# Attention A: softmax weights evicted straight from PSUM, projections spread over the group, main causal mask added by VectorE

**Trace summary.** One profiled execution on the slowest core, in us unless ns is written; L12 is line 12 of the kernel. 1 busy time (PEld: TensorE's weight loads), 2 busy tenths in 40 slices (PEclk: granted clock), 3 DMA queues, 4 the chain that ended last, 5 costly groups with the idle time before them and its releaser, 6 DMA issues.

```text
span 1199.8 us, 15946 instructions; the slowest of 8 cores (1188.4 to 1199.8 us)
## 1 busy us (share of the span) xinstructions
PE 1086.2 (91%) x5560; PEld 825.2 (69%) x5560; DVE 871.5 (73%) x1554; ACT 609.1 (51%) x1193; POOL 328.4 (27%) x167
## 2 busy tenths in 40 slices
PE   2989999999989989999989998787998999999958
PEld 2856766766766766766766775555886788887747
DVE  7746996997997897887898889985367324745852
ACT  4415665675676676666667578774112101215710
POOL 2112530540440450350351321464023000012510
PEclk9989989989999999998999999888998999998979
DMA  6043042042042142142132034333520202214200
GB/s 212 18 97 86 1 121 73 10 121 70 13 115 59 29 116 52 36 111 56 37 94 71 21 67 109 89 125 95 188 71 1 70 1 95 81 53 104 68 0 36
DMA packets 32334, 86.09 MB, mean 72 GB/s; under 512 B 10462, under 2 KB 11518, under 8 KB 32254
## 3 DMA queue, kind: packets, MB, share of 16 engines
q1 hardware_dynamic: 31966, 84.03, 25.5%
q0 software_dynamic: 288, 1.05, 0.2%
HBM read 47.09 MB, written 10.44 MB: 48 GB/s over the span
## 4 chain that ended last, share of the span: by engine, by line
PE 68%; DVE 20%; POOL 4%; issue 3%; ACT 3%; DMA 2%; SPq 1%; ACTq 0%; DVEq 0%; POOLq 0%
PE banks L1046 18%; PE banks L1775 13%; PE banks L705 7%; DVE prob_lo L686 6%; DVE m_part L605 5%; PE banks L576 4%; PE banks L642 3%; PE banks L444 2%; PE banks L787 2%; PE banks L2009 2%; PE banks L1765 2%; PE banks L2114 2%; PE banks L1199 2%; DVE y L730 1%; PE banks L2083 1%
## 5 line engine op out<-in xcount | busy, mean ns | idle before, releaser
L686 DVE TENSOR_TENSOR prob_lo<-prob,prob_hi 128x512 fp32r<-128x512 f32 x357 | 307.7, 862 | 4.4 <-ACT prob_hi L665 3.7
L665 ACT CAST prob_hi<-prob 128x512 fp32r<-128x512 f32 (+3 forms) x384 | 197.0, 513 | 199.2 <-PE banks L705 194.5
L605 DVE TENSOR_REDUCE m_part<-banks 128x1 f32<-128x512 f32 (+3 forms) x384 | 209.5, 548 | 87.4 <-PE banks L579 60.2
L655 ACT ACTIVATE prob<-banks 128x512 f32<-128x512 f32 (+3 forms) x384 | 187.2, 487 | 21.9 <-DVE prob_lo L686 19.3
L576 PE MATMUL banks<-kst,qst 96*128 96x512 f32 (+3 forms) x384 | 158.2, 415 | 20.7 <-DVE m_part L605 17.1
L705 PE MATMUL banks<-prob_hi,vst 128*96 128x512 f32 (+3 forms) x384 | 146.1, 380 | 23.3 <-DVE prob_lo L686 9.7
L642 PE MATMUL banks<-qst,kst 98*128 98x512 f32 (+3 forms) x384 | 138.3, 360 | 3.3 <-ACT prob L655 3.1
L705 PE MATMUL banks<-prob_lo,vst 128*96 128x512 f32 (+3 forms) x384 | 136.3, 355 | 0.0
L1046 PE MATMUL banks<-xt_hi,wq_hi 128*128 128x512 f32 x336 | 115.2, 418 | 1.7 <-DVE vst L853 1.7
L1046 PE MATMUL banks<-xt_lo,wq_hi 128*128 128x512 f32 x336 | 111.6, 407 | 0.0
L1046 PE MATMUL banks<-xt_hi,wq_lo 128*128 128x512 f32 x336 | 111.0, 406 | 0.0
(11 more groups left out here) (277 smaller groups left out, 2083.9 us busy)
## 6 DMA issues: line engine op xcount, KB each, us to landing
wq_raw<-w_qkv_dram SPq DMA_DIRECT2D x24, 512.0 KB, 4.0
X<-x_in_dram SPq DMA_DIRECT2D x8, 1024.0 KB, 9.5
qst<-srcq_hi SPq DMA_DIRECT2D x64, 128.0 KB, 2.4
kst<-srck_hi SPq DMA_DIRECT2D x64, 128.0 KB, 2.4
w_raw<-w_base_dram SPq DMA_DIRECT2D x12, 512.0 KB, 6.5
qst<-srcq_lo SPq DMA_DIRECT2D x32, 128.0 KB, 2.4
kst<-srck_lo SPq DMA_DIRECT2D x32, 128.0 KB, 2.5
vt<-rd_dram SPq DMA_DIRECT2D x32, 128.0 KB, 2.7
```

The source lines that it names most:

```text
L605: dve.tensor_reduce(m_part[:, j % 2, col:col + 1], max_bank(n)[:, 0:k1 - k0], AX.X, ALU.max).then_inc(SA.max_used, 1)
L655: act.activation(SA.prob[:, k % HA.ring, 0:q1 - q0], main_bank(k)[:, 0:q1 - q0], ACT.Exp, scale=SCALE_A).then_inc(SA.exp_done, 1)
L665: act.copy(SA.phl[0][:, k % HA.ring, 0:q1 - q0], SA.prob[:, k % HA.ring, 0:q1 - q0]).then_inc(SA.hi_done, 1)
L686: eng.tensor_tensor(SA.phl[1][:, k % HA.ring, 0:q1 - q0], SA.prob[:, k % HA.ring, 0:q1 - q0], raw(SA.phl[0][:, k % HA.ring, 0:q1 - q0]), A ...
```

**Starting point.**

| what | value |
|---|---|
| time, median of 3 runs | 1203.62 us (1203.02 to 1205.16) |
| profiled execution, slowest core (0), span | 1199.8 us |
| spans of the 8 cores | 1188.4 to 1199.8 us |
| mean granted TensorE clock, core 0 | 0.944 |
| PE busy | 1086.2 us, 91% |
| VectorE (DVE) busy | 871.5 us, 73% |
| ScalarE (ACT) busy | 609.1 us, 51% |
| GpSimd (POOL) busy | 328.4 us, 27% |

**Task.**

```python
qkv = jnp.einsum('btc,oc->bto', x, w_attn)
q, k, v = jnp.split(qkv, 3, axis=-1)
...
q = _apply_rope(q, cos, sin)
k = _apply_rope(k, cos, sin)
scores = jnp.einsum('bhqd,bhkd->bhqk', q, k) / jnp.sqrt(jnp.asarray(hd, x.dtype))
scores = jnp.where(causal, scores, jnp.asarray(-jnp.inf, x.dtype))
attn = jax.nn.softmax(scores, axis=-1)
y = jnp.einsum('bhqk,bhkd->bhqd', attn, v)
...
y = y + jnp.einsum('bhqk,xhkd->bhqd', ascores, av)
```

**Patch.** The exp is written back into its PSUM bank, and both the high part (ScalarE) and the low part (VectorE) are read from there, so the score banks go from two to three, and the next scores wait for the low part instead of the exp. The causal mask of the main scores, 32 matmuls a group, becomes a VectorE add on 128 columns of the PSUM bank. The two result banks become one, evicted by one ScalarE copy; three DMAs carry its rows to their places and GpSimd adds high and low parts of a whole group. VectorE makes all low parts in the last group. The projections go in six halves to other slots: the next group's Q half 1, K and V over slots 0 to 20 and 25 to 34, and Q half 0 of the group after it in slots 41 to 47. The orders of the blocks change too. The core of the diff (most removed lines stand above, in the kernel before):

```diff
-        order = ((0, 1), (1, 1), (7, 1), (0, 0), (2, 1), (6, 1), (3, 1), (2, 0), (5, 1), (4, 1), (1, 0), (3, 0))
+        order = ((0, 1), (7, 1), (1, 1), (6, 1), (2, 1), (5, 1), (3, 1), (4, 1), (0, 0), (3, 0), (1, 0), (2, 0))
-        order = ((2, 0), (3, 0), (4, 0), (0, 0), (5, 0), (6, 0), (6, 1), (1, 0), (7, 0), (5, 1), (4, 1), (7, 1))
+        order = ((2, 0), (4, 1), (5, 1), (6, 0), (7, 0), (7, 1), (6, 1), (3, 0), (1, 0), (4, 0), (0, 0), (5, 0))
-        self.ring = 3
-        self.lag = self.ring - 1
+        self.banks = 3
+        self.ring = 4
+        self.lag = 2
-        self.result = [(h, self.last[h] + self.lag + 1 - self.n) for h in (1, 0)]
+        self.result = {self.n * j + self.last[h] + self.lag + 1: (j, h) for j in range(4) for h in (1, 0)}
...
-        mask_main = keep("mask_main", [P, P], BF16)
+        mask_main = keep("mask_main", [P, P], F32)
...
-            if not (first and k < 2):
-                pe.wait_ge(SA.exp_done, u - 1)
+            if u >= HA.banks:
+                pe.wait_ge(SA.lo_done, u - HA.banks + 1)
             kt, q0, q1 = HA.main[c]
-            diag = q0 == kt * P
-            bank = main_bank(k)
-            mm = pe.matmul(bank[:, 0:q1 - q0], kst[:, j % 4, kt * P:(kt + 1) * P], qst[:, j % 4, q0:q1],
-                           start=True, stop=True)
-            if diag:
-                mm = pe.matmul(bank[:, 0:P], ident16[:], mask_main[:], start=False, stop=True, skip_group_check=True)
-            mm.then_inc(SA.st_ready, 1)
+            bank = main_bank(u)
+            pe.matmul(bank[:, 0:q1 - q0], kst[:, j % 4, kt * P:(kt + 1) * P], qst[:, j % 4, q0:q1],
+                      start=True, stop=True).then_inc(SA.st_ready, 1)
...
+        def dve_mask(dve, g, k):
+            kt, q0, q1 = HA.main[k % HA.n]
+            u = HA.slots * g + k
+            if q0 != kt * P:
+                return
+            dve.wait_ge(SA.st_ready, u + 1)
+            diagonal = main_bank(u)[:, 0:P]
+            dve.tensor_tensor(diagonal, diagonal, mask_main[:], ALU.add).then_inc(SA.masked, 1)
+        def act_exp(act, g, k):
+            kt, q0, q1 = HA.main[k % HA.n]
+            u = HA.slots * g + k
+            scores = main_bank(u)[:, 0:q1 - q0]
+            if q0 == kt * P:
+                act.wait_ge(SA.masked, MASKS * g + masks_before(k + 1))
+            else:
+                act.wait_ge(SA.st_ready, u + 1)
+            act.activation(scores, scores, ACT.Exp, scale=SCALE_A).then_inc(SA.exp_done, 1)
...
+        def act_hi(act, g, k):
+            kt, q0, q1 = HA.main[k % HA.n]
+            u = HA.slots * g + k
             act.wait_ge(SA.exp_done, u + 1)
+            if u >= HA.ring:
                 act.wait_ge(SA.pv_done, u - HA.ring + 1)
+            act.copy(phl[0][:, u % HA.ring, 0:q1 - q0], main_bank(u)[:, 0:q1 - q0]).then_inc(SA.hi_done, 1)
+        def dve_lo(dve, g, k):
             kt, q0, q1 = HA.main[k % HA.n]
+            u = HA.slots * g + k
+            dve.wait_ge(SA.hi_done, u + 1)
+            dve.tensor_tensor(phl[1][:, u % HA.ring, 0:q1 - q0], main_bank(u)[:, 0:q1 - q0],
+                              raw(phl[0][:, u % HA.ring, 0:q1 - q0]), ALU.subtract).then_inc(SA.lo_done, 1)
...
+            pe.wait_ge(SA.lo_done, u + 1)
+            if k == 0:
+                pe.wait_ge(SA.v_lo, 2 * g + 2)
+            if kt == 0 and y_index(g, j, half):
+                pe.wait_ge(SA.y_in, y_index(g, j, half))
             for s in range(2):
+                mm = pe.matmul(y_bank_a[:, q0 - half * HALF:q1 - half * HALF], vst[:, kt, value_slot(g, j), :],
+                               phl[s][:, u % HA.ring, 0:q1 - q0], start=(kt == 0 and s == 0),
+                               stop=True, skip_group_check=True)
             mm.then_inc(SA.pv_done, 1)
...
+        def act_y(act, g, j, half):
             n = y_index(g, j, half)
+            act.wait_ge(SA.pv_done, HA.slots * g + HA.n * j + HA.last[half] + 1)
+            if n >= 2:
+                act.wait_ge(SA.y_rows[n % 2], 48 * (n // 2))
+            act.copy(y_out[:, n % 2, :], y_bank_a).then_inc(SA.y_in, 1)
+        def sp_y(sp, g, j, half):
             n = y_index(g, j, half)
+            sp.wait_ge(SA.y_in, n + 1)
+            if g and j == 0 and half == 1:
+                sp.wait_ge(y_mul, g)
+            heads, cols, at = slice(32 * j, 32 * j + 32), slice(half * HALF, (half + 1) * HALF), 32 * j + 16 * half
+            sp.dma_start(y[heads, cols], y_out[0:32, n % 2, :]).then_inc(SA.y_rows[n % 2], 16)
+            sp.dma_start(y_low[heads, cols], y_out[32:64, n % 2, :]).then_inc(SA.y_rows[n % 2], 16)
+            sp.dma_start(d_col[at:at + 16, :], y_out[64:65, n % 2, :]).then_inc(SA.y_rows[n % 2], 16)
...
+        PROJECT_AT = {Q0: range(41, 48), Q1: range(0, 7), K0: range(7, 14), K1: range(14, 21), V0: range(25, 30), V1: range(30, 35)}
+        KEYS_VALUES_AT, TURN_KEYS_AT = range(21, 25), 26
+        SCORES_AT, TURN_V_AT = (36, 37), (38, 39)
+        COPY_OUT_AT = {0: Q0, 7: Q1, 14: K0, 21: K1, 30: V0, 35: V1}
+        ADAPTER_EVICT, ADAPTER_OUT_AT = 25, (37, 38)
+        ROPE_DVE_AT, ROPE_HI_AT = (1, 8, 15, 22), (4, 11, 18, 25)
+        ADAPTER_KEYS_DVE, VALUES_AT = 27, (39, 40)
+        RECIPROCALS = 6
+        WEIGHTS, STACKS = (16, 30, 36), (27, 29, 39, 1)
+        DENOMINATORS, STORE, ADAPTER_STORE = 4, 14, 41
+        PROJECTION = 3 * CC
...
+        def a_result_add(eng, g):
+            wait_y_rows(eng, g)
+            eng.tensor_tensor(y[:], y[:], y_low[:], ALU.add).then_inc(y_added, 1)
+        def a_result(eng, g):
+            eng.wait_ge(rden_in, 64 * g + 64)
+            eng.wait_ge(y_added, g + 1)
+            eng.tensor_tensor(rden[:], y[:], rden[:], ALU.mult).then_inc(y_mul, 1)
...
+            jobs = {}
             if more >= 1:
+                jobs = {job: pe_job(pe, g + 1, job) for job in (Q1, K0, K1, V0, V1)}
+            if more >= 2:
+                jobs[Q0] = pe_job(pe, g + 2, Q0)
             for k in range(HA.slots):
                 if k + 1 < HA.slots or more:
+                    pe_scores(pe, g, k + 1)
                 pe_max(pe, g, k + HA.lead, last=not more)
+                for job, products in jobs.items():
+                    if k in PROJECT_AT[job]:
+                        pe_job_step(pe, products, PROJECT_AT[job], k)
...
         def dve_a_group(dve, g, first, more):
             for k in range(HA.slots):
                 dve_max(dve, g, k + HA.lead, first, last=not more)
-                if not lo_by_pool(g, k):
-                    a_lo(dve, g, k)
-                j, c = divmod(k, HA.n)
-                for half, at_c in HA.result:
-                    if c == at_c and j > 0:
-                        if j == 1 and half == 1 and not first:
-                            dve.wait_ge(y_mul, g)
-                        dve_y(dve, g, j - 1, half)
-                    elif c == at_c and not first:
-                        dve_y(dve, g - 1, 3, half)
-                if k == 1 and not first:
-                    dve_a_values(dve, g, 1)
-                if k == TURN_V + 1 and more:
-                    dve_a_values(dve, g + 1, 0)
-                if not more:
-                    dve_adapter(dve, k)
+                if k + 1 < HA.slots or more:
+                    dve_mask(dve, g, k + 1)
+                dve_lo(dve, g, k)
...
             if not more:
+                a_result_add(pool, g - 1)
+                a_result(pool, g - 1)
+                pool_adapter_zero(pool)
                 for k in range(HA.slots):
-                    if lo_by_pool(g, k):
-                        a_lo(pool, g, k)
-                    if k == 4:
-                        pool_adapter_zero(pool)
-                    if k == RESULT:
-                        pool_a_result(pool, g - 1)
                     pool_adapter(pool, k)
-            elif not first:
-                pool_a_result(pool, g - 1)
-            for p in range(2):
-                if more:
-                    a_rope(pool, g + 1, p)
+                return
+            pool_a_rope(pool, g + 1, 0)
```

More of the change, by code:

```diff
@@ L538, in main_bank @@
         def main_bank(k):
-            return banks[:, 4 + k % 2, :]
+            return banks[:, 4 + k % HA.banks, :]
+        y_bank_a = banks[0:VROW, 7, :]
         def max_index(j, i, first):
@@ L658, in act_hi, with masks_before @@
-        def act_hi(act, g, k, first=False):
-            kt, q0, q1 = HA.main[k % HA.n]
-            u = HA.slots * (g) + k
+            bank = main_bank(u)
+            pe.matmul(bank[:, 0:q1 - q0], kst[:, j % 4, kt * P:(kt + 1) * P], qst[:, j % 4, q0:q1],
+                      start=True, stop=True).then_inc(SA.st_ready, 1)
+        def masks_before(k):
+            return sum(HA.main[i % HA.n][0] * P == HA.main[i % HA.n][1] for i in range(k))
+        MASKS = masks_before(HA.slots)
+        def dve_mask(dve, g, k):
+            kt, q0, q1 = HA.main[k % HA.n]
+            u = HA.slots * g + k
[4 more added lines that the diff above has]
```

(212 more changed lines are left out.)

286 lines of the change are left out of this document (92 added, 194 removed).

**Effect.** Faster: a run takes 2.7% less time than it did.

The kernel takes 1170.27 us, median of 5 runs, where it took 1203.62 us: a ratio of 0.9727, 95% interval 0.9702 to 0.9751, so 33 us less. The profiled execution took 1177.48 us, with a span of 1175.7 us on its slowest core.

A forecast was written before the change was run, and what follows sets the result against it. It took TensorE to set attention A's pace in packed slots and VectorE in the others; 7.2 + 2 - 0.7 is 8.5 us a group, over seven groups about 60 us, giving 1143 us, between 1108 and 1185.

The forecast's parts named there:

- Filling the gaps: Attention A, slots without projections: most of TensorE's 4.1 us idle and 3.1 us lowered-clock time returns, 7.2 us a group.
- the spread projections fill them: Attention A: projections spread over more slots fill TensorE's gaps, so most of 7.2 us a group returns.
- the cheaper low parts: Attention A, VectorE: low parts read from PSUM save up to 0.35 us on each of 24 blocks a group.
- Moving the mask off TensorE: Attention A: TensorE drops 32 mask matmuls of 233 ns each, overlapped, counted as 2 us gained a group.
- Seven groups with the same gain: Attention A: 8.5 us gained in each of seven groups with projections, about 60 us.
- the rest of the kernel, counted as untouched: Everything outside attention A: no change in time was forecast.
- The last group even: Last group of attention A, where VectorE loses GpSimd's help with low parts: counted as neither gain nor loss.
- The feared other way: Attention A: mask, exp, high, low loop sets 2 us a slot, 96 us a group, about 1235 us; slower given 0.08.

The follow-up runs named there:

- eviction alone: Changed kernel with the main mask added by TensorE and the projections packed into 22 of 48 slots: 1214.06 us, ratio 1.0114 to the kernel before.
- spreading alone: Changed kernel with main mask by TensorE, exp written to SBUF, both parts made from there, two result buffers: median 1217.82 us, ratio 1.0096 to before.

**Why the prediction was right on the way and the range, and nearly twice too large in the gain.**

- **Main cause.** The kernel became 33 us faster (1203.6 to 1170.3 us) because eviction straight from PSUM and spread projections together keep TensorE fed through the middle groups of attention A, less what the VectorE mask costs. With both and the mask left on TensorE the kernel took 1154.8 us, with TensorE busy 99.3% of the middle groups at full clock; with eviction alone it took 1214.1 us (ratio to before 1.011), with spreading alone about as long (ratio 1.010), neither faster than before. The mask on VectorE takes back about 15 us.
- **Filling the gaps, forecast at 7.2 us a group: right, though in the changed kernel only in part.** The forecast read that VectorE sets the pace in slots without projections while TensorE idles and its clock falls. With the mask left on TensorE both are gone from the middle groups: on core 5 TensorE idled 21.5 us in four of them before and 2.5 us then, its granted clock rose from 0.97 to 1.00, and a group went from 91.0 to 82.5 us. The 7.2 us were read from four slices of 5 us; over whole groups 4.8 us of idle and 4.1 us of busy time went, so that the sizes come this close is in part luck. In the changed kernel the clock is 1.00 too, but 16.0 us of idle time remain, and a group takes 83.3 us: 7.7 us less, where 8.5 was summed.
- **That the spread projections fill them: wrong by themselves.** The sum gives the 7.2 us to the spread projections and has no term for the cheaper low parts (1030 to 681 ns, close to what was forecast), which it names beside them. Packed projections leave TensorE idle with cheap low parts too: with eviction alone VectorE's busy share fell to 66%, and a group still took 91.0 us. And with low parts from SBUF, spread projections gave 2.6 us a group: GpSimd's instructions hold those low parts up, VectorE is busy 53 us more in four groups, and TensorE waits for it. Each part alone also changed the orders of the blocks, the result bank and the add of the result that GpSimd now makes, and spreading alone had one buffer fewer for the softmax weights than the changed kernel; what those are worth was not separated.
- **Moving the mask off TensorE, counted as 2 us gained a group: right in TensorE's work, wrong in the time.** In four middle groups on core 5 TensorE is busy 9.6 us less without the 32 small matmuls a group (326.5 to 316.8 us), but idles 13.5 us more (2.5 to 16.0), most of it waiting for late low parts. Put back on TensorE, the mask makes a middle group 0.8 us shorter, the first 2.7, the last with projections 3.4 and the last of all 5.2 us. Whether the 288 ns that the mask puts between the scores and the exp of two of three blocks does this, or the 9 us of work a group that it adds to VectorE's queue, no run separated.
- **Seven groups with the same gain: wrong, five have it.** This is the largest miss. By the means of the stages the kernel gained 30.4 of the 59.5 us summed; of the 29 missing, the first and the seventh group are 15.4, the last group 6.9, the five middle groups 4.0, and the rest of the kernel, counted as untouched, 2.8 (its cause is open). The first group went from 97.9 to 99.4 us: half of the next group's Q is now computed in it, and the interval from its first scores to the next takes 11.3 us instead of 7.3 on core 5; the mask is 2.7 us of the loss, and the rest of it is open. The seventh was at 86.5 us before, with less work for GpSimd than a middle group (19.5 us for 30.9), and went only to 83.4: it has 24 projection matmuls fewer than the middle groups now and still takes as long, so TensorE does not set its pace; with the mask by TensorE it takes 80.0 us.
- **The last group even: wrong, it lost 6.9 us** (91.8 to 98.7). Of that, the VectorE mask is 5.2 us. The loss of GpSimd's help with the low parts is real in the old eviction, 12 us when that help alone was removed, but the cheaper eviction makes most of it good: with the mask by TensorE the last group takes 93.5 us.
- **The feared other way**, a loop of mask, exp, high and low part that sets every slot at 2 us, did not come in the middle groups (1.74 us a slot); in the last group the slots did take 2.06 us, but it has other work too, and no run shows that the loop set them.

**What to carry to other kernels.**

When two engines take turns at setting the pace, relieving one in its stretches and spreading the other's work can be one change: measure them together before dropping either, since here each alone read as no gain and both, with the mask left on TensorE, gave 49 us. Before work is moved off the busiest engine, ask whether its new place feeds that engine: here 32 short adds a group on VectorE, between scores and exp, cost more than the 32 matmuls they replaced. And before a gain per group is multiplied, look for the groups at the ends, which have other work.

**What the runs showed of the hardware.**

A VectorE subtract with both inputs in SBUF that starts behind a GpSimd instruction is held while that one runs: 512 columns took 0.68 us alone and up to 2.43 us behind one. With spreading alone, two GpSimd instructions ended at 464.18 and 472.05 us, and the subtracts behind them at 464.73 and 472.60, 0.55 us later each. In four middle groups before the change, the 62 of 96 such subtracts with no GpSimd instruction beside them took at most 0.694 us, the 34 others 1.54 us on average. With one input in PSUM the longest of 193 took 0.695 us, beside as much GpSimd work (129.6 us, 123.7 before):

```profile
L686 DVE TENSOR_TENSOR prob_lo<-prob,prob_hi x193: 268/677/2427, 276.9 to 641.4; 128x512 fp32r<-128x512 f32 x97, 128x384 fp32r<-128x384 f32 x32, 128x128 fp32r<-128x128 f32 x32, 128x256 fp32r<-128x256 f32 x32
```
```profile
L693 DVE TENSOR_TENSOR prob_lo<-banks,prob_hi x193: 277/558/695, 267.1 to 599.9; 128x512 fp32r<-128x512 f32 x96, 128x384 fp32r<-128x384 f32 x33, 128x256 fp32r<-128x256 f32 x32, 128x128 fp32r<-128x128 f32 x32
```

These are the durations (least, median, longest, ns) on core 5, before and after. The Trainium skill, "SBUF — State Buffer", section "Who interferes with whom", states this as a rule: a VectorE instruction with two SBUF inputs contends with a GpSimd instruction that reads SBUF, and one with at most one SBUF input does not, outside the modes in which VectorE itself uses two ports. The trace agrees on both sides, with the numbers above.
